# A routed feed-forward with a gated time mix: the padding transfer ahead of the output weight's, the places of expert rows made two steps sooner, and four groups' shared parts ahead of the last sums

## The chip, the cores and the metric

The kernel runs on one core of a Trainium2 chip. The metric is the device time of one execution in microseconds; the median of three executions of the kernel before is 362.42 us (361.4 to 362.68). The profile is of one further execution, which took 361.68 us and has a span of 359.9 us; the remaining 1.8 us lie around the span.

## The reference

The input x is 4 sequences of 1024 rows with 256 channels, 4096 rows in all. A first layer norm gives xn. Two branches read it:

```
s   = xn + (R * (S * first + K) * V) @ Wo.T      # time mix: K, V, R are projections of a second norm
                                                 # of xn mixed with its previous row; S is a scan
                                                 # over the rows, S_t = S_(t-1) * decay + K_t
f   = shared expert (silu(xn Wg) * (xn Wu)) Wd
      + the two best of 8 experts of each row, each weighted
out = x + s * silu(f)
```

The two experts of a row are chosen by the sigmoid of 8 router logits. Each expert has an inner width of 128.

## The kernel before, in words

The rows are cut into 32 tiles of 128 rows, 4 tiles to a group, 8 groups. Everything is written out by hand for the five engines, with semaphores; each engine works its list in order. What is called a queue here is the list of one engine.

**Shared stage (to 60 us).** SyncE (SP) loads x, the weights of the experts and `wa` (the three projections of the time mix). ScalarE (ACT) and VectorE (DVE) split values into a high and a low part, TensorE (PE) transposes, and computes gate and up of the shared expert and the router logits. The products of gate and up stay in `h_all`.

**Order of the time mix (60 to 201 us).** DVE's `route` works out for each row the two places it takes in a list sorted by expert, `sorted_rows` in HBM, which has 71 tiles of 128 places. That list is first filled whole with a padding row by one DMA of SP, `sorted_rows<-pad_row` (L325). In SP's list this DMA stands behind the load of the output weight `wo_f` (L321), which waits until DVE has made the low parts of five experts, since `wo_f` takes the room of expert 4's staging. GpSimd (POOL) waits for the padding (`pads_out`) and the places (`places_set`, the last of which is DVE L790), and then scatters all 32 tiles twice (L454, 64 indirect DMAs, 8 per group). Between groups POOL also adds the output of the time mix into `rows` (`add_y`, L441): after the scatters of group 1 it adds group 0, after those of group 2 group 1, and after all scatters groups 6 and 7. Groups 2 to 5 are added by DVE (L1010). ACT copies group g's output into `y_new` (`copy_y`, L616) for POOL; there is one `y_new`, so the copy of group 1 waits until POOL has added group 0 (`s_set`), and PE's next transposes (L1186, in `z_transposes`) wait in `y_read` for this copy. PE's projections are L1221; DVE scans (L993), mixes (L950) and multiplies (L975, L979).

**Expert stage (201 to 308 us).** 71 sorted tiles go through a pipeline of four steps: in step s PE transposes tile s, computes gate and up of tile s-1, transposes the product of tile s-2 and makes the down product of tile s-3. DVE in step s makes the low part of tile s (L1046), the product of tile s-1 (L1052), the low part of the product of tile s-2 (L1056), the row numbers `dest` of tile s-3 from two columns that travel with each row (L1066), and copies every second tile's result (L1071; ACT copies the others, L700). POOL scatters each result by `dest` into `expert_rows` (L466). `xring`, `yring` and `dest` have 8 slots each: DVE's `dest` of a tile waits until the scatter of the tile 8 before has landed (`yring_out`), and SP loads a new tile into an `xring` slot once the transposes and the `dest` of the old one are done (L336).

**The tail (308 us to the end).** SP loads back the two expert results of each row (L359, 1 MB per group, group 0 in four loads of a tile). For each tile PE adds in one PSUM area of 256 columns the shared expert's down product (`shared_part`, L1385) and the first result times its weight, a diagonal matrix (`first_part`, L1389). Each is shown as two records of a matmul. DVE then adds the second result (`gate_sum`, L1080, 4 instructions per group), ACT takes the silu (L709), DVE multiplies by `rows` (`gate_product`, L1089), POOL adds x (L479) and SP stores. DVE's order is sum 0, product 0, sum 1, sum 2, product 1, sum 3, product 2, and so on to sum 6, product 5, then the last group in two halves. Each product adds one to `gated_set`.

Group 0's areas are in four banks, the others' in two banks each, of the 8 there are. PE first makes shared parts of groups 0, 1 and 2 (L1385, some of them twice, 16 in all), while the scatters land. Then it goes through the groups: for group 3 and on it first waits for `gated_set` of at least g-3 (1 at least), and makes each tile's shared part right ahead of its first part.

Of the kernel before, what the change touches and what calls it, by code (L numbers as in the profile page):

```python
# [32 lines left out]
ALU = mybir.AluOpType  # L33
ACT = mybir.ActivationFunctionType
AX = mybir.AxisListType
ds = bass.ds

P = 128
# [6 lines left out]
GT = GROUP // P  # L45
# [66 lines left out]
def gated_time_mix_kernel(nc, x, vectors, bias, router, wo, wr_wv_wk, expert_w, out):  # L112
# [6 lines left out]
    with ExitStack() as ctx:  # L119
# [176 lines left out]

        def group_banks(g):

            if g == 0:
                return bank[:, 0:GT, 0:C]  # L300
            at_ = 2 * ((g + 1) % 4)
            return bank[:, at_:at_ + 2, :].rearrange("p b (t c) -> p (b t) c", c=C)

        def sum_of(g, t):
# [3 lines left out]
        @block.sync  # L308
        def _(sp):
            for c, (start_, end) in enumerate(CHUNKS):  # L310
                sp.dma_start(rows[:, start_:end, 0:C], x_tiles[:, start_:end, :]).then_inc(x_in[c], 16)
                if c == 0:
                    sp.dma_start(stage[:, SHARED, 0:EW - C], expert_w[:, SHARED, 0:EW - C]).then_inc(shared_in, 16)
            sp.dma_start(shared_down[:], expert_w[:, SHARED, EW - C:EW]).then_inc(shared_down_in, 16)
            for e in range(0, EXPERTS, 4):
                sp.dma_start(stage[:, e:e + 4], expert_w[:, e:e + 4]).then_inc(experts_in[e // 4], 16)
            sp.dma_start(wa[:], wr_wv_wk).then_inc(wa_in, 16)


            sp.wait_ge(experts_lo_set, 5)  # L320
            sp.dma_start(wo_f, wo).then_inc(attn_in, 16)  # L321

            sp.wait_ge(pad_set, 3)
            sp.wait_ge(wa_in, 16)
            sp.dma_start(sorted_rows.rearrange("(i p) c -> p i c", p=P),  # L325
                         pad_row[:].unsqueeze(1).to_broadcast([P, SORTED_TILES, ROW])).then_inc(pads_out, 16)


            for g in range(GROUPS):
                sp.wait_ge(scattered[g], 16 * TOPK * GT)  # L330

            def load_sorted(i, slot, reused):
                if reused:
                    sp.wait_ge(e_t_done, i - XRING + 1)
                    sp.wait_ge(dest_set, i - XRING + 1)
                sp.dma_start(xring[:, slot, :], sorted_rows[i * P:(i + 1) * P, :]).then_inc(xring_in[slot], 16)  # L336

            sp.wait_ge(r_done, 2 * GROUPS - 2)
            for r in range(XRING // 2):
                load_sorted(r, r, False)  # L340
            sp.wait_ge(v_done, 2 * GROUPS - 2)
            for r in range(XRING // 2, XRING):
                load_sorted(r, r, False)

            for k in range(GROUPS):
                for r in range(XRING):
                    if (k + 1) * XRING + r < SORTED_TILES:
                        load_sorted((k + 1) * XRING + r, r, True)
                if k == 0:
                    sp.wait_ge(s_set, by_pool(GROUPS))  # L350
                    sp.wait_ge(y_added, 2 * by_dve(GROUPS))
                sp.dma_start(x_of[k], x_tiles[:, k * GT:(k + 1) * GT, :]).then_inc(x_again_in, 16)


            for n in range(YRING):
                sp.wait_ge(yring_out[n], 16 * ((SORTED_TILES - n + YRING - 1) // YRING))

            def load_y(g, first_, tiles, landed):
                sp.dma_start(y_slots[g % 2][:, g // 2 % (Y_SLOTS // 2), first_:first_ + tiles],  # L359
                             expert_tiles[:, g * GT + first_:g * GT + first_ + tiles, :]).then_inc(landed, 16)  # L360

            sp.wait_ge(e_down_done, SORTED_TILES)
            for t in range(GT):
                load_y(0, t, 1, y_first[t])
            for g in range(1, GROUPS):
                if g >= Y_SLOTS:
                    sp.wait_ge(first_done, g - Y_SLOTS + 1)
                    sp.wait_ge(sum_set, g - Y_SLOTS + 1)
                load_y(g, 0, GT, y_in[g % Y_SLOTS])
            for g in range(GROUPS - 1):  # L370
                sp.wait_ge(out_set, g + 1)
                sp.dma_start(out_tiles[:, g * GT:(g + 1) * GT, :], x_of[g]).then_inc(out_out, 16)
            for half in range(2):
                first_ = (GROUPS - 1) * GT + 2 * half
                sp.wait_ge(last_out_set, half + 1)
                sp.dma_start(out_tiles[:, first_:first_ + 2, :],
                             x_of[GROUPS - 1][:, 2 * half:2 * half + 2]).then_inc(out_out, 16)
            sp.wait_ge(out_out, 16 * (GROUPS + 1))
# [437 lines left out]
        def _(dve):  # L816
# [221 lines left out]
            def step(s):  # L1038
                u = s

                def has(d):
                    return 0 <= s - d < SORTED_TILES

                if has(0):
                    dve.wait_ge(e_hi_set, s + 1)
                    nc.vector.tensor_tensor(in_lo[:, u % 2, 0:C], bank[:, u % 2, 0:C], f32(in_hi[:, u % 2, 0:C]),  # L1046
                                            ALU.subtract).then_inc(e_lo_set, 1)
                if has(1):
                    dve.wait_ge(e_silu_set, s)
                    if has(3):  # L1050
                        dve.wait_ge(e_ht_done, s - 2)
                    nc.vector.tensor_tensor(h_t[:, (u - 1) % 2, :], bank[:, 2 + (u - 1) % 2, INNER:2 * INNER],  # L1052
                                            silu_t[:, (u - 1) % 2, :], ALU.mult).then_inc(e_h_set, 1)
                if has(2):
                    dve.wait_ge(e_hhi_set, s - 1)
                    nc.vector.tensor_tensor(mid_lo[:, u % 2, 0:INNER], bank[:, 4 + u % 2, 0:INNER],  # L1056
                                            f32(mid_hi[:, u % 2, 0:INNER]), ALU.subtract).then_inc(e_hlo_set, 1)
                if has(3):
                    slot = (u - 3) % XRING

                    dve.wait_ge(xring_in[slot], 2 * (s - 3 - slot) + 16)
                    if has(3 + XRING):

                        dve.wait_ge(yring_out[slot], 2 * (s - 3 - slot))

                    nc.vector.scalar_tensor_tensor(dest[:, slot:slot + 1], xring[:, slot, C + 1:C + 2],  # L1066
                                                   my_place[:, ds(s - 3, 1)], xring[:, slot, C:C + 1],
                                                   ALU.is_equal, ALU.add).then_inc(dest_set, 1)
                if has(3) and (u - 3) % 2 == 1:
                    dve.wait_ge(e_down_done, s - 2)  # L1070
                    nc.vector.tensor_copy(yring[:, (u - 3) % YRING, :], bank[:, 7, 0:C]).then_inc(e_y_set[1], 1)  # L1071
# [51 lines left out]
        def _(pe):  # L1123
# [256 lines left out]
                elif t == 0:  # L1380
                    pe.wait_ge(y_in[g % Y_SLOTS], 16 if g % Y_SLOTS == 0 else 16 * (g // Y_SLOTS + 1))

            def shared_part(g, t, alone=False):
                tile = g * GT + t
                nc.tensor.matmul(sum_of(g, t), h_all[:, tile * P:(tile + 1) * P], shared_down[:], start=True, stop=alone)  # L1385

            def first_part(g, t):
                y_landed(g, t)
                mm = nc.tensor.matmul(sum_of(g, t), diagonals[:, g * GT + t, :],  # L1389
                                      y_slots[g % 2][:, g // 2 % (Y_SLOTS // 2), t, 0:C], start=False, stop=True)  # L1390
                if t == GT - 1 or g == GROUPS - 1 and t % 2 == 1:
                    mm.then_inc(first_done, 1)

# [1 line left out]

            pe.wait_ge(shared_down_in, 16)
            pe.wait_ge(diagonal_set, TILES)
            for turn in range(2):
                if turn == 0:
                    pe.wait_ge(e_lo_set, SORTED_TILES)  # L1400
                    pe.wait_ge(e_h_set, SORTED_TILES)
                for t in range(GT):
                    shared_part(0, t, turn == 0)
                if turn == 0:
                    pe.wait_ge(e_hlo_set, SORTED_TILES)
                    for b in range(2):
                        pe.wait_ge(e_y_set[b], (SORTED_TILES + 1 - b) // 2)
                for g in (1, 2):
                    for t in (0, 2):
                        shared_part(g, t, turn == 0)  # L1410
            for g in range(GROUPS):
                if g >= 3:
                    pe.wait_ge(gated_set, max(1, g - 3))
                for t in range(GT):
                    if g >= 3 or g >= 1 and t % 2 == 1:
                        shared_part(g, t)
                    first_part(g, t)


# [32 lines left out]
```

## Time and profile before

| | before |
|---|---|
| median of 3 executions | 362.42 us |
| profiled execution | 361.68 us, span 359.9 us |
| PE, DVE, ACT, POOL busy | 312.0, 272.6, 207.0, 183.7 us |
| PE's granted clock, mean | 0.943 of full |
| chain that ended last | PE 56%, DMA 14% (10% is the padding), DVE 8%, POOL 8%, ACT 6% |

The chain of waits is followed back from the last instruction; an engine's idle time off that chain costs nothing. A clock of 1.00 is 2.4 GHz, one of 0.50 is 1.2 GHz.

### The profile page before, as it was taken

The page shows a single profiled execution, that of the slowest core. Times are in us where ns is not written, and L with a number is a line of the kernel's source. Part 1 is how long each engine was busy: PE and PEld are TensorE (multiplying, and loading weights), DVE is VectorE, ACT ScalarE, POOL GpSimd, SP SyncE. Part 2 cuts the span into 40 slices and gives each one's busy share as a digit, 9 for nine tenths or more (in the row PEclk, how much of TensorE's full clock was granted, in tenths as well). Part 3 has the DMA queues.
Part 4 walks back from the last instruction along what each step waited for, and adds up shares of the span by engine and source line. Part 5 has one row for each costly group of instructions (what it writes and reads, how often), then busy time and mean ns, then how long its engine had stood idle before and what let it go on. Part 6 is the DMA issues. An engine that isn't in the chain of part 4 may idle for free.

```text
span 359.9 us, 6436 instructions
## 1 busy us (share of the span) xinstructions
PE 312.0 (87%) x1679; PEld 234.4 (65%) x1679; DVE 272.6 (76%) x725; ACT 207.0 (57%) x503; POOL 183.7 (51%) x194
## 2 busy tenths in 40 slices
PE   5597988875999399999998999999999999959950
PEld 5375666333645255555654899999999999728840
DVE  3887787999979369999997387888777877126890
ACT  3697787929562664674622677777777776112230
POOL 3214163000377887777762266666666666402670
PEclk9699899996999799999999999999999999979995
DMA  7970003999422222222224067777776675299953
GB/s 247 379 323 0 3 0 84 305 314 270 136 86 88 74 88 101 92 103 95 98 88 117 3 165 233 212 219 211 222 250 194 205 219 187 65 326 386 360 179 117
DMA packets 44097, 61.60 MB, mean 171 GB/s; under 512 B 4637, under 2 KB 35232, under 8 KB 43808
## 3 DMA queue, kind: packets, MB, share of 16 engines
q1 hardware_dynamic: 37152, 44.32, 40.7%
q0 software_dynamic: 6480, 16.85, 12.8%
q8 instruction: 16, 0.26, 0.3%
q14 instruction: 17, 0.14, 0.1%
q10 hardware_dynamic: 432, 0.02, 0.1%
HBM read 30.76 MB, written 31.33 MB: 173 GB/s over the span
## 4 chain that ended last, share of the span: by engine, by line
PE 56%; DMA 14%; DVE 8%; POOL 8%; ACT 6%; issue 5%; SPq 1%; ACTq 0%; POOLq 0%; DVEq 0%
PE bank L1221 11%; DMA sorted_rows<-pad_row 10%; PE bank L1128 9%; PE bank L1130 8%; PE bank L1129 8%; POOL sorted_rows L454 5%; PE bank L1339 5%; PE bank L1389 3%; ACT rows L497 3%; PE bank L1385 3%; PE bank L1358 2%; DMA wx_lo<-expert_rows 2%; PE bank L1140 2%; PE bank L1186 1%; DMA rows<-x 1%
## 5 line engine op out<-in xcount | busy, mean ns | idle before, releaser
L454 POOL DMA_INDIRECT sorted_rows<-rows,place x64 | 68.9, 1077 | 56.3 <-DMA sorted_rows<-pad_row 37.4
L466 POOL DMA_INDIRECT expert_rows<-scratch,dest x71 | 69.9, 985 | 37.8 <-issue 21.4
L1221 PE MATMUL bank<-scratch,wa 128*128 128x512 f32 x96 | 46.7, 632 | 3.0 <-DVE scratch L950 2.0
L1128 PE MATMUL bank<-wx_hi,in_hi 128*128 x142 | 46.2, 326 | 0.3 <-DVE in_lo L1046 0.3
L1046 DVE TENSOR_TENSOR in_lo<-bank,in_hi 128x256 fp32r<-128x256 f32 x71 | 30.0, 423 | 13.3 <-ACT in_hi L683 11.9
L1130 PE MATMUL bank<-wx_hi,in_lo 128*128 x142 | 40.0, 282 | 0.0
L1129 PE MATMUL bank<-wx_lo,in_hi 128*128 x142 | 39.9, 281 | 0.0
L1221 PEld LDWEIGHTS bank<-scratch,wa 128*128 128x128 f32 x96 | 18.7, 205 | 23.7 <-issue 21.2
L688 ACT ACTIVATE scratch<-bank 128x128 f32<-128x128 f32 x71 | 19.7, 278 | 23.8 <-PE bank L1130 23.8
L1221 PE MATMUL bank<-xring,wa 128*128 128x512 f32 x64 | 29.7, 596 | 1.9 <-ACT scratch L609 1.2
L1052 DVE TENSOR_TENSOR scratch<-bank,scratch 128x128 f32<-128x128 f32 x71 | 20.7, 292 | 13.0 <-ACT scratch L688 6.8
L683 ACT CAST in_hi<-bank 128x256 fp32r<-128x256 f32 x71 | 26.7, 376 | 6.8 <-PE bank L1339 6.5
L1339 PE MATMUL bank<-ident,xring 128*128 128x128 f32 x142 | 27.5, 276 | 0.8 <-issue 0.2
L1128 PEld LDWEIGHTS bank<-wx_hi,in_hi 128*128 128x128 f32 x142 | 26.7, 188 | 1.9 <-issue 1.0
L709 ACT ACTIVATE bank<-bank 128x1024 f32<-128x1024 f32 (+1 forms) x9 | 8.2, 913 | 32.7 <-DVE bank L1080 32.7
L1129 PEld LDWEIGHTS bank<-wx_lo,in_hi 128*128 128x128 f32 x142 | 26.9, 190 | 0.0
L1130 PEld LDWEIGHTS bank<-wx_hi,in_lo 128*128 128x128 f32 x142 | 26.7, 188 | 0.0
L1128 PE MATMUL bank<-wx_hi,mid_hi 128*128 x71 | 26.0, 366 | 0.2 <-DVE mid_lo L1056 0.2
L404 POOL TENSOR_TENSOR rstd<-tmp_a,rstd 128x4 f32<-128x4 f32 x8 | 8.7, 1093 | 33.2 <-DVE tmp_a L855 33.2
L479 POOL TENSOR_TENSOR scratch<-scratch,rows 128x1024 f32<-128x1024 f32 x5 | 10.9, 2175 | 22.6 <-DVE rows L1089 22.6
L1385 PE MATMUL bank<-shared_down,h_all 128*128 128x256 f32 x80 | 21.8, 386 | 0.0
L1221 PEld LDWEIGHTS bank<-xring,wa 128*128 128x128 f32 x64 | 11.6, 190 | 14.7 <-issue 13.6
(197 smaller groups left out, 859.8 us busy)
## 6 DMA issues: line engine op xcount, KB each, us to landing
sorted_rows<-pad_row SPq DMA_DIRECT2D x1, 9159.0 KB, 34.5
xring<-sorted_rows SPq DMA_DIRECT2D x71, 129.0 KB, 2.6
rows<-x SPq DMA_DIRECT2D x8, 512.0 KB, 7.9
wx_lo<-expert_rows SPq DMA_DIRECT2D x4, 1024.0 KB, 11.7
scratch<-expert_w SPq DMA_DIRECT2D x2, 1536.0 KB, 12.0
wx_hi<-expert_rows SPq DMA_DIRECT2D x3, 1024.0 KB, 14.5
scratch<-x SPq DMA_DIRECT2D x5, 512.0 KB
out<-scratch SPq DMA_DIRECT2D x5, 512.0 KB, 5.7
```

The source lines that it names most:

```text
L454: nc.gpsimd.indirect_dma_start(sorted_rows, bass.IndirectOffsetOnAxis(ap=place[:, t:t + 1], axis=0), rows[:, t, :], None).then_inc(scatter ...
L466: nc.gpsimd.indirect_dma_start(expert_rows, bass.IndirectOffsetOnAxis(ap=dest[:, r:r + 1], axis=0), yring[:, r % YRING, :], None, bounds_c ...
L683: nc.scalar.copy(in_hi[:, u % 2, 0:C], bank[:, u % 2, 0:C]).then_inc(e_hi_set, 1)
L688: nc.scalar.activation(silu_t[:, (u - 1) % 2, :], bank[:, 2 + (u - 1) % 2, 0:INNER], ACT.Silu).then_inc(e_silu_set, 1)
L1046: nc.vector.tensor_tensor(in_lo[:, u % 2, 0:C], bank[:, u % 2, 0:C], f32(in_hi[:, u % 2, 0:C]), ALU.subtract).then_inc(e_lo_set, 1)
L1052: nc.vector.tensor_tensor(h_t[:, (u - 1) % 2, :], bank[:, 2 + (u - 1) % 2, INNER:2 * INNER], silu_t[:, (u - 1) % 2, :], ALU.mult).then_inc ...
L1128: nc.tensor.matmul(out_ap, hi_l, hi_r, start=first_, stop=False)
L1129: nc.tensor.matmul(out_ap, hi_l, lo_r, start=False, stop=False)
L1130: return nc.tensor.matmul(out_ap, lo_l, hi_r, start=False, stop=last_)
L1221: mm = nc.tensor.matmul(bank[:, bank_no, :], wa[:, w, k, d * P:(d + 1) * P], mixed[:, k * GROUP:(k + 1) * GROUP], start=k == 0, stop=k == ...
L1339: mm = nc.tensor.transpose(bank[:, u % 2, k * P:(k + 1) * P], xring[:, slot, k * P:(k + 1) * P], ident[:])
L1385: nc.tensor.matmul(sum_of(g, t), h_all[:, tile * P:(tile + 1) * P], shared_down[:], start=True, stop=alone)
```

## The change

Three edits. SP issues the padding ahead of the load of `wo`. DVE makes `dest` of tile s-1 in step s, right behind the product of tile s-1 and ahead of the low part of tile s-2, where it made that of tile s-3 at the end. In the tail all groups have two banks, PE makes the shared parts of groups 0 to 3 ahead of the first parts, and those of group g+3 behind the first parts of group g, once `gated_set` is g. DVE's order in the tail is unchanged.

```diff
         def group_banks(g):
-            if g == 0:
-                return bank[:, 0:GT, 0:C]
-            at_ = 2 * ((g + 1) % 4)
+            at_ = 2 * (g % 4)
...
-            sp.wait_ge(experts_lo_set, 5)
-            sp.dma_start(wo_f, wo).then_inc(attn_in, 16)
             sp.wait_ge(pad_set, 3)
             sp.wait_ge(wa_in, 16)
             sp.dma_start(sorted_rows.rearrange("(i p) c -> p i c", p=P),
                          pad_row[:].unsqueeze(1).to_broadcast([P, SORTED_TILES, ROW])).then_inc(pads_out, 16)
+            sp.wait_ge(experts_lo_set, 5)
+            sp.dma_start(wo_f, wo).then_inc(attn_in, 16)
...
                     nc.vector.tensor_tensor(h_t[:, (u - 1) % 2, :], bank[:, 2 + (u - 1) % 2, INNER:2 * INNER],
                                             silu_t[:, (u - 1) % 2, :], ALU.mult).then_inc(e_h_set, 1)
+                    slot = (u - 1) % XRING
+                    dve.wait_ge(xring_in[slot], 2 * (s - 1 - slot) + 16)
+                    if has(1 + XRING):
+                        dve.wait_ge(yring_out[slot], 2 * (s - 1 - slot))
+                    nc.vector.scalar_tensor_tensor(dest[:, slot:slot + 1], xring[:, slot, C + 1:C + 2],
+                                                   my_place[:, ds(s - 1, 1)], xring[:, slot, C:C + 1],
+                                                   ALU.is_equal, ALU.add).then_inc(dest_set, 1)
...
-                if has(3):
-                    slot = (u - 3) % XRING
...
-            def shared_part(g, t, alone=False):
+            def shared_parts(g):
+                for t in range(GT):
+                    tile = g * GT + t
+                    nc.tensor.matmul(sum_of(g, t), h_all[:, tile * P:(tile + 1) * P], shared_down[:],
+                                     start=t % 2 == 0, stop=False)
...
+            pe.wait_ge(e_lo_set, SORTED_TILES)
+            shared_parts(0)
+            pe.wait_ge(e_h_set, SORTED_TILES)
+            shared_parts(1)
+            pe.wait_ge(e_hlo_set, SORTED_TILES)
+            shared_parts(2)
+            for b in range(2):
+                pe.wait_ge(e_y_set[b], (SORTED_TILES + 1 - b) // 2)
+            shared_parts(3)
             for g in range(GROUPS):
-                if g >= 3:
-                    pe.wait_ge(gated_set, max(1, g - 3))
                 for t in range(GT):
-                    if g >= 3 or g >= 1 and t % 2 == 1:
-                        shared_part(g, t)
                     first_part(g, t)
+                if g >= 1 and g + 3 < GROUPS:
+                    pe.wait_ge(gated_set, g)
+                    shared_parts(g + 3)
```

## Rows read from the trace of the kernel before

**Rows 1.** Timeline of DVE (first row) and POOL: start us, us, what [idle before, releaser].

```profile
80.75 0.19 DVE L790 TENSOR_SCALAR rows<-my_place 128x32 f32<-128x32 f32 x1
...
94.56 1.24 POOL L454 DMA_INDIRECT sorted_rows<-rows,place  x1 [37.38 <-DMA sorted_rows<-pad_row]
...
117.71 2.19 POOL L441 TENSOR_TENSOR rows<-scratch,rows 128x1024 f32<-128x1024 f32 x1
```

**Rows 2.** Timeline of ACT: copies of groups 0 and 1.

```profile
99.01 0.58 ACT L616 COPY scratch<-bank 128x512 f32<-128x512 f32 x1
...
119.98 0.58 ACT L616 COPY scratch<-bank 128x512 f32<-128x512 f32 x1 [9.43 <-POOL rows L441]
```

**Rows 3.** Timeline of PE: projection, stalled and undisturbed transposes, last output.

```profile
65.98 3.67 PE L1221 MATMUL bank<-scratch,wa 128*128 128x512 f32 x8 [0.96 <-DVE h_all L880]
...
122.81 1.97 PE L1186 MATMUL bank<-ident,diagonals 128*128 128x128 f32 x8 [6.39 <-ACT scratch L616]
...
153.91 1.04 PE L1186 MATMUL bank<-ident,diagonals 128*128 128x128 f32 x8
...
197.04 3.72 PE L1235 MATMUL bank<-scratch 128*128 128x256 f32 x16 [1.35 <-DVE scratch L979]
```

**Rows 4.** Windows: length; busy us of PE, loads, DVE, ACT, POOL; clock, DMA.

```profile
116.00:123.00 7.00, 0.61 (x2) 0.19 (x2) 1.60 (x3) 3.02 (x6) 5.90 (x6) 0.85 0.17 61
...
154.00:168.00 14.00, 14.00 (x57) 8.22 (x56) 13.74 (x21) 8.93 (x16) 10.67 (x11) 1.00 0.26 94
...
204.00:306.00 102.00, 101.15 (x826) 97.02 (x825) 81.03 (x308) 73.37 (x273) 65.65 (x67) 1.00 0.68 205
```

**Rows 5.** Timeline of DVE in the tail.

```profile
323.67 1.23 DVE L1089 TENSOR_TENSOR rows<-bank,rows 128x1024 f32<-128x1024 f32 x1 [1.07 <-ACT bank L709]
...
329.55 1.66 DVE L1080 SCALAR_TENSOR_TENSOR bank<-wx_hi,weight,bank 128x256 f32<-128x256 f32 x4 [0.93 <-PE bank L1389]
331.13 1.22 DVE L1089 TENSOR_TENSOR rows<-bank,rows 128x1024 f32<-128x1024 f32 x1
...
343.37 1.67 DVE L1080 SCALAR_TENSOR_TENSOR bank<-wx_hi,weight,bank 128x256 f32<-128x256 f32 x4 [0.66 <-PE bank L1389]
```

**Rows 6.** DMA issues: count, KB each, us from issue to landing.

```profile
sorted_rows<-pad_row SPq DMA_DIRECT2D x1, 9159.0 KB, 34.5
...
wa<-wr_wv_wk SPq DMA_DIRECT2D x1, 768.0 KB, 14.9
...
scratch<-wo SPq DMA_DIRECT2D x1, 256.0 KB, 3.2
```

**Rows 7.** Timeline of SP's queue.

```profile
11.62 0.43 SPq L317 DMA_DIRECT2D wa<-wr_wv_wk  x1
59.30 0.33 SPq L321 DMA_DIRECT2D scratch<-wo  x1
59.74 0.38 SPq L325 DMA_DIRECT2D sorted_rows<-pad_row  x1
```

**Rows 8.** Timeline of DVE: scans of groups 3 and 5.

```profile
129.82 2.45 DVE L993 TENSOR_TENSOR_SCAN scratch<-decay,last_s,bank 128x512 f32<-128x512 f32 x2 [3.16 <-PE bank L1221]
...
158.51 2.44 DVE L993 TENSOR_TENSOR_SCAN scratch<-decay,last_s,bank 128x512 f32<-128x512 f32 x2
```

**Rows 9.** `dest` by line, 210 to 300 us; landing of POOL's scatters.

```profile
L1066 DVE SCALAR_TENSOR_TENSOR dest<-xring,my_place 128x1 uint32<-128x1 f32 x61 | 12.8, 210 | 0.1
...
DMA to landing us min/median/max: 2.1/3.0/4.0
```

**Rows 10.** Timeline of PE in the tail.

```profile
307.99 7.07 PE L1385 MATMUL bank<-shared_down,h_all 128*128 128x256 f32 x32
...
322.57 1.22 PE L1389 MATMUL bank<-wx_lo,diagonals 128*128 128x256 f32 x2 [1.77 <-DMA wx_lo<-expert_rows]
...
325.90 0.59 PE L1385 MATMUL bank<-shared_down,h_all 128*128 128x256 f32 x2
```

**Rows 11.** A window of the tail, columns as in rows 4.

```profile
316.00:320.00 4.00, 2.31 (x6) 1.02 (x6) 0.00 (x0) 0.00 (x0) 0.00 (x0) 0.85 0.82 247
```

More of the change, by code:

```diff
@@ L1057, in step @@
                                             f32(mid_hi[:, u % 2, 0:INNER]), ALU.subtract).then_inc(e_hlo_set, 1)
-                if has(3):
-                    slot = (u - 3) % XRING
[L1061 to L1068, printed above, removed]
                 if has(3) and (u - 3) % 2 == 1:
@@ L1381, in y_landed @@
                     pe.wait_ge(y_in[g % Y_SLOTS], 16 if g % Y_SLOTS == 0 else 16 * (g // Y_SLOTS + 1))
-            def shared_part(g, t, alone=False):
-                tile = g * GT + t
-                nc.tensor.matmul(sum_of(g, t), h_all[:, tile * P:(tile + 1) * P], shared_down[:], start=True, stop=alone)
+            def shared_parts(g):
[3 more added lines that the diff above has]
+                                     start=t % 2 == 0, stop=False)
             def first_part(g, t):
@@ L1389, in first_part @@
                 mm = nc.tensor.matmul(sum_of(g, t), diagonals[:, g * GT + t, :],
-                                      y_slots[g % 2][:, g // 2 % (Y_SLOTS // 2), t, 0:C], start=False, stop=True)
+                                      y_slots[g % 2][:, g // 2 % (Y_SLOTS // 2), t, 0:C], start=False, stop=t % 2 == 1)
                 if t == GT - 1 or g == GROUPS - 1 and t % 2 == 1:
@@ L1397, in _ @@
             pe.wait_ge(diagonal_set, TILES)
[L1398 to L1401, printed above, removed]
-                for t in range(GT):
[L1403 to L1411, printed above, removed]
-                if g >= 3:
-                    pe.wait_ge(gated_set, max(1, g - 3))
-                for t in range(GT):
-                    if g >= 3 or g >= 1 and t % 2 == 1:
-                        shared_part(g, t)
+            pe.wait_ge(e_lo_set, SORTED_TILES)
[7 more added lines that the diff above has]
+            shared_parts(3)
+            for g in range(GROUPS):
+                for t in range(GT):
                     first_part(g, t)
+                if g >= 1 and g + 3 < GROUPS:
+                    pe.wait_ge(gated_set, g)
+                    shared_parts(g + 3)
 def kernel(**inputs):
```

## The prediction

> **What bounds the kernel now.** I read the summary of the chain of waits first (10% of the span is the padding DMA), then the timelines of the engines in the three places that the diff touches. POOL sits idle for 37.38 us before its first scatter, released by the padding [rows 1]. Idle time of POOL alone costs nothing, so the question is who waits for POOL. The reader is to see it in three rows in line. POOL adds group 0 of the time mix only at 117.71, behind 16 scatters that began at 94.56 [rows 1]. ACT's copy of group 1 stands still for 9.43 us until then [rows 2]. PE's next transposes stand idle for 6.39 us behind that copy [rows 3]. Later in the time mix PE and DVE are both full: 14.00 and 13.74 us of a stretch of 14.00 [rows 4]. The expert stage is PE's: 101.15 busy of 102.00 us at clock 1.00, DVE 81.03 [rows 4]. In the tail DVE waits for PE ahead of every group sum, 0.66 us before the last whole one [rows 5].
>
> **Edit 1, padding first.** `wa` is issued at 11.62 and lands 14.9 us later, at 26.5; the padding then goes out instead of at 59.74, and lands 34.5 us later, at 61.0 instead of 94.3 [rows 6, 7]. POOL now opens by the places, which DVE finishes at 80.94 (80.75 + 0.19) [rows 1], so the first scatter starts at 81.2, 13.4 us sooner. The 16 scatters up to `add_y` took 117.71 - 94.56 = 23.15 us, so the addition starts at 104.35 and ends at 106.55. It needs ACT's copies of group 0, which end at 99.6 [rows 2]. ACT was ready for the copy of group 1 at 119.98 - 9.43 = 110.55, so it no longer waits. PE starts its transposes at 122.81 - 6.39 = 116.42.
>
> The stall costs more than its idle time, since the clock fell in it, to 0.85 in the mean over 116 to 123 [rows 4]: the transposes took 1.97 where undisturbed ones took 1.04 [rows 3]. From the transposes to DVE's scan it was 129.82 - 122.81 = 7.01 us; in the undisturbed group 5 it is 158.51 - 153.91 = 4.60 [rows 3, 8]. The scan so comes at 116.42 + 4.60 = 121.02, 8.8 us sooner. From there DVE is as full as in the stretch of rows 4, so the shift is kept to the end of the stage. I take -8.8. Bounds: -6.4 if only PE's idle time goes; -9.4 if all behind ACT's copy comes sooner by the whole of ACT's idle time.
>
> What else moves: the `wo` load now stands behind the padding in SP's list. It still goes out at 59.3, when its own wait ends [rows 7], and PE wants it at 65.98 [rows 3]. The padding leaves the DMA engines at 61.0, and 3.2 us more [rows 6] make 64.3, so 1.7 us are left and I cost it at nothing. Were it later by its 3.2 us again, 1.5 us would be lost. The Trainium skill (DMA: Bandwidth & Descriptors, section "Queues, rings and completion order") says that on each DMA engine one issuing engine's descriptors are consumed in ring order, which speaks against the change, as the load must wait for the padding. By that rule it lands at 64.3, without it at 62.5; both are ahead of 65.98, and no row of the kernel before has the two in this order. The loads of `xring`, which wait for the last scatter, get sooner too, but PE wants the first only after its last projection.
>
> **Edit 2, `dest` two steps sooner.** Nothing is added: 71 instructions of 0.21 us before and after. A step takes 90/61 = 1.48 us [rows 9] and is PE's [rows 4]. The low part behind `dest` comes up to 0.21 us later, and PE asks for it only in its next step. The new wait is for the scatter of the tile 8 before; behind it stand DVE's low part and copy, and PE waits for these. That scatter has its result in step s+3; give it one step, 1.48, to start, and at most 4.0 to land [rows 9]: 5.5 us. `dest` asks for it six steps later, 8.9 us. So it is met with 3.4 us to spare, where it had 6.4. Had it to wait, each of the 63 steps that reuse a slot would pay the lack. At the end of the stage results and not places come last, so no more than one `dest` of 0.21 is gained. I take 0, bounds -0.2 to +0.2.
>
> **Edit 3, the tail.** Up to 322.57 nothing moves: 16 shared parts before and after, 7.07 us [rows 10], over before the results land. Then PE has the shared parts of groups 0 to 3 behind it, 8 fewer in the way. But those of groups 4 to 7 stand behind the first parts of groups 1 to 4, each behind a wait for `gated_set` of g, that is the product of group g-1. On DVE that product stands behind the sum of group g, and that sum needs the first parts of group g. From group 2 on PE stops after its first parts until DVE has made a sum and a product, and only then makes the shared parts and the next group's first parts, for which DVE in turn waits. Step by step:
>
> 7.07 us for 32 records less the last one's end of 0.17 is a pitch of 0.216. Group 1's first parts are 8 records from 322.57, done at 325.9 by the pace of the 8 that stood there [rows 10]. `gated_set` is 1 at 324.90 (323.67 + 1.23 [rows 5]), so shared 4 runs to 327.6 and first 2 to 329.5, as before: sum 2 at 329.55, product 1 from 331.13 to 332.35 [rows 5]. Now the lockstep. A turn is PE's 16 records, 3.46 + 0.17, DVE's 1.58 + 1.22 (from a sum's start to the product's, and the product [rows 5]), and 0.2 for hand-overs: 6.6 us. It comes three times, behind products 1, 2 and 3, so sum 5 starts at 332.35 + 3 x 6.6 - 2.8 = 349.35. First 6 and 7 follow on PE without a wait, 1.73 each, so DVE is full from there: product 4, then sum 6 at 349.35 + 2.8 = 352.1, where it was 343.37 [rows 5]. That is +8.7. What follows on DVE stays as it is, and so does the store behind it.
>
> Then the clock. In each turn PE is idle for 3.0 us. Over 316 to 320 PE was busy for 2.31 of 4.00 us, and the clock fell within it, mean 0.85 [rows 11]. A gap of 1.35 us ahead of the last output left it high: 16 records took 3.72, a pitch near 0.22 [rows 3]. With the clock low, 8 records took 325.90 - 322.57 = 3.33 us instead of 1.73, so 1.6 us were lost before it rose [rows 10]. Three gaps with zero to three falls make 0 to 4.8 us. I take half, 2.4: 3.0 us are longer than the gap that kept the clock, but each has 3.6 us of full work on both sides. Edit 3: +8.7 + 2.4 = +11.1, bounds +8.7 and +13.5.
>
> **Sum** against the profiled execution's 361.68: -8.8 + 0 + 11.1 = +2.3, so 364.0. That execution lay 0.7 below the median of the runs, so the median is forecast at 364.7.
>
> **Rivals** (times as medians).
>
> The clock falls in all three gaps: 367.1. The Trainium skill (TensorE: Matmul & The Clock Gate, section "HAM oscillation — how this bites in real kernels") tells of a kernel in which each burst of matmuls is followed by a wait and each next burst starts at the low clock, and so speaks against this change. For it: the fall within 316 to 320 [rows 11]. Against: bursts of 3.6 us. 0.16. It falls in none: 362.3, or 361.7 with the larger gain of edit 1. 0.16.
>
> Edit 1 brings only the idle time, -6.4, as something else takes over (ACT, which would have copies, sets and mixes in a row): 367.1, or with no and three falls 364.7 to 369.5. Against it: ACT is busy for 8.93 of 14.00 us in the undisturbed stretch [rows 4]. 0.10. Or edit 1 gives nothing, since something not seen holds POOL back: 373.5. 0.04.
>
> The other side: no lockstep. If the wait for `gated_set` were always met when PE gets there, the 8 parts of lead would take PE off the tail's path, and DVE would set it with 2.8 us a group. From sum 2 to sum 6 that is 4 x 2.8 = 11.2 instead of 343.37 - 329.55 = 13.8 [rows 5], so -2.6, and with edit 1 -11.4: 351. It is decided by whether product 1 is done before first 2 ends. For it speaks only that the wait is met for group 1; against it DVE's order, in which product g-1 follows sum g. 0.10, and 0.03 for a gain that I have overlooked.
>
> **How the numbers follow.** The forecast with one or two falls, 363.9 to 365.5, has 0.41. Within 0.5% (360.6 to 364.2, about what a measurement of this kernel can tell from no change) lie the case of no fall, 0.16, and 0.20 of the forecast's own: 0.36. Slower: the other 0.21, 0.16 and 0.14, together 0.51. Faster: 0.13. The range, 360.5 to 370, leaves out the faster cases and the one where edit 1 gives nothing. The likeliest case with every number of falls and the bounds of edit 1 has 361.7 to 369.5.
>
> **What would show it.** POOL's first scatter at 81, released by DVE; no idle time of 6 us on PE near 116; the scan of group 3 at 121. Expert steps of 1.48 us still. In the tail PE idle for about 3 us three times, released by DVE's product L1089, and DVE's group sums 6.6 us apart instead of 3.45. I am wrong if those gaps are missing, if the stretch from the first sum to the end isn't at least 8 us longer, or if a new wait stands in the time mix.

## The result, and the profile after

The changed kernel takes 367.75 us, median of four runs (366.43 to 368.46), against 362.55 (361.4 to 363.11) before: a ratio of 1.0143, with a 95% interval of 1.0105 to 1.0182. It is slower by 5.2 us. The profiled execution has a span of 366.1 us, 6.2 more than before. The forecast was 364.7 and slower, so the sign was right and the size too small: 2.3 us of loss were summed where 5.2 us (medians) and 6.2 us (spans) are measured. 367.75 lies inside the stated range of 360.5 to 370.

The front of the kernel first. SP's queue and two DMA issues of the changed kernel (issue: count, KB, us to landing) answer to [rows 6, 7]:

```profile
26.61 0.38 SPq L319 DMA_DIRECT2D sorted_rows<-pad_row  x1
59.28 0.33 SPq L323 DMA_DIRECT2D scratch<-wo  x1
...
sorted_rows<-pad_row SPq DMA_DIRECT2D x1, 9159.0 KB, 33.8
...
scratch<-wo SPq DMA_DIRECT2D x1, 256.0 KB, 3.3
```

The padding leaves at 26.6 and has landed at 60.4; the output weight lands 3.3 us after its issue, at 62.6, and PE's first projection starts at 65.95, as before. So the later place of the `wo` load cost nothing.

Timelines of POOL and DVE in the changed kernel, and in the last three lines of ACT and PE (start us, us, what, [idle before, releaser]) answer to [rows 1, 3, 8]:

```profile
81.77 1.24 POOL L451 DMA_INDIRECT sorted_rows<-rows,place  x1 [24.60 <-issue]
...
102.81 2.19 POOL L438 TENSOR_TENSOR rows<-scratch,rows 128x1024 f32<-128x1024 f32 x1
...
102.59 2.96 DVE L976 TENSOR_TENSOR scratch<-scratch 128x512 f32<-128x512 f32 x1
...
109.49 2.33 DVE L990 TENSOR_TENSOR_SCAN scratch<-decay,bank 128x512 f32<-128x512 f32 x2
...
116.85 2.18 POOL L438 TENSOR_TENSOR rows<-scratch,rows 128x1024 f32<-128x1024 f32 x1 [1.22 <-ACT scratch L613]
...
117.62 0.69 DVE L972 TENSOR_TENSOR scratch<-scratch,bank 128x512 f32<-128x512 f32 x1 [0.63 <-PE bank L1214]
118.34 1.24 DVE L976 TENSOR_TENSOR scratch<-scratch 128x512 f32<-128x512 f32 x1
...
123.65 2.45 DVE L990 TENSOR_TENSOR_SCAN scratch<-decay,last_s,bank 128x512 f32<-128x512 f32 x2
...
105.59 0.62 ACT L600 CAST mid_hi<-scratch 128x512 fp32r<-128x512 f32 x1 [4.19 <-DVE scratch L976]
...
112.41 1.96 PE L1214 MATMUL bank<-xring,wa 128*128 128x512 f32 x4 [1.49 <-ACT scratch L606]
...
119.06 1.04 PE L1179 MATMUL bank<-ident,diagonals 128*128 128x128 f32 x8
```

POOL opens at 81.77 (forecast 81.2) and adds group 0 at 102.81 (104.35), and PE's 6.39 us of idle time are gone. But look at DVE's multiply L976 (L979 in the kernel before): 2.96 us where it takes 0.69. It starts at 102.59, just ahead of POOL's addition, and ends at 105.55, 0.55 us after it. The same happens beside the addition of group 1: L976 at 118.34 takes 1.24 us and ends 0.55 us after it. Between the two starts a multiply of the same size, L972 at 117.62, which reads one operand from PSUM (`bank`): it runs within that addition from end to end and takes its 0.69 us. The last three lines are the way from the multiply at 102.59 to PE: ACT stands 4.19 us for it, and PE then stands 1.49 us for ACT ahead of a projection of group 2, before it comes to the transposes of group 3. The scan of group 3 comes at 123.65, 6.2 us sooner than [rows 8] had it and not 8.8.

The tail, where the loss is. DVE in the changed kernel, from group 2's sum on, answers to [rows 5]; L1073 are the group sums, L1082 the products:

```profile
323.86 1.66 DVE L1073 SCALAR_TENSOR_TENSOR bank<-wx_hi,weight,bank 128x256 f32<-128x256 f32 x4 [2.54 <-PE bank L1385]
325.44 1.22 DVE L1082 TENSOR_TENSOR rows<-bank,rows 128x1024 f32<-128x1024 f32 x1
332.15 1.66 DVE L1073 SCALAR_TENSOR_TENSOR bank<-wx_lo,weight,bank 128x256 f32<-128x256 f32 x4 [5.50 <-PE bank L1385]
...
340.26 1.66 DVE L1073 SCALAR_TENSOR_TENSOR bank<-wx_hi,weight,bank 128x256 f32<-128x256 f32 x4 [5.32 <-PE bank L1385]
...
346.87 1.67 DVE L1073 SCALAR_TENSOR_TENSOR bank<-wx_lo,weight,bank 128x256 f32<-128x256 f32 x4 [3.81 <-PE bank L1385]
...
349.57 1.65 DVE L1073 SCALAR_TENSOR_TENSOR bank<-wx_hi,weight,bank 128x256 f32<-128x256 f32 x4
```

and PE in the changed kernel (L1380 shared parts, L1385 first parts), to [rows 10]:

```profile
321.94 1.89 PE L1385 MATMUL bank<-wx_hi,diagonals 128*128 128x256 f32 x8
326.71 2.71 PE L1380 MATMUL bank<-shared_down,h_all 128*128 128x256 f32 x8 [2.88 <-DVE rows L1082]
329.21 2.90 PE L1385 MATMUL bank<-wx_lo,diagonals 128*128 128x256 f32 x8
335.00 3.50 PE L1380 MATMUL bank<-shared_down,h_all 128*128 128x256 f32 x8 [2.88 <-DVE rows L1082]
...
343.11 1.99 PE L1380 MATMUL bank<-shared_down,h_all 128*128 128x256 f32 x8 [2.88 <-DVE rows L1082]
```

Both engines now wait for each other in turn. PE idles 2.88 us three times, each time released by DVE's product; DVE idles 5.5, 5.3 and 3.8 us, each time released by PE. The sums of groups 2 to 5 lie 8.29, 8.11 and 6.61 us apart, where they were 3.45. The first two turns are longer than the third because the clock fell in the gaps: PE's 8 records take 2.71, 2.90 and 3.50 us there, and 1.99 in the third. Windows of the changed kernel, columns as in [rows 4]:

```profile
324.00:328.00 4.00, 1.29 (x6) 1.12 (x7) 2.65 (x5) 1.01 (x1) 1.27 (x1) 0.98 1.06 390
328.00:332.00 4.00, 4.00 (x12) 3.02 (x10) 0.00 (x0) 0.00 (x0) 0.91 (x1) 0.59 1.06 385
...
340.00:344.00 4.00, 1.12 (x6) 0.82 (x5) 2.79 (x5) 1.01 (x1) 0.87 (x1) 1.00 0.00 0
344.00:348.00 4.00, 4.00 (x21) 3.51 (x20) 1.13 (x3) 0.00 (x0) 1.31 (x1) 1.00 0.39 131
```

The book of the span: PE starts the 16 shared parts of the tail at 301.56 instead of 307.99 (-6.4); sum 2 follows 22.30 us later instead of 21.56 (+0.7); and from sum 2 to sum 6 it is 25.71 us instead of 13.82 (+11.9). Together +6.2, the difference of the spans.

### The profile page after: what moved, and what is told of

Read it like the earlier page. It is cut to its first block, busy times and chain, and to the rows that moved or that the text cites. A ratio compares the mean times of both kernels' runs of the same rounds, so it can differ in the third digit from the quotient of the medians.

```text
span 366.1 us, 6403 instructions
## 1 busy us (share of the span) xinstructions
PE 311.1 (85%) x1663; PEld 233.0 (64%) x1663; DVE 275.0 (75%) x725; ACT 207.0 (57%) x503; POOL 183.1 (50%) x194
## 4 chain that ended last, share of the span: by engine, by line
PE 66%; DVE 15%; ACT 6%; issue 5%; DMA 4%; POOL 2%; SPq 0%; ACTq 0%; DVEq 0%; POOLq 0%
PE bank L1214 18%; PE bank L1121 9%; PE bank L1123 9%; PE bank L1122 8%; PE bank L1332 5%; PE bank L1385 3%; ACT rows L494 3%; PE bank L1380 3%; DVE bank L1073 3%; PE bank L1133 2%; PE bank L1351 2%; DMA wx_lo<-expert_rows 2%; PE bank L1228 2%; DVE rows L1082 2%; PE bank L1179 1%
## 5 line engine op out<-in xcount | busy, mean ns | idle before, releaser
L1380 PE MATMUL bank<-shared_down,h_all 128*128 128x256 f32 x64 | 18.0, 439 | 8.7 <-DVE rows L1082 8.7
L600 ACT CAST mid_hi<-scratch 128x512 fp32r<-128x512 f32 x12 | 7.4, 618 | 25.4 <-DVE scratch L976 25.4
```

## The experiments

The kernel before had a median of 361.15 us beside e1 to e4, and of 362.62 beside e5 to e8, so ratios to it are compared.

| kernel | median, us | ratio to before (95%) | span |
|---|---|---|---|
| changed kernel | 367.75 | 1.0143 (1.0105 to 1.0182) | 366.1 |
| e1 padding first alone | 355.24 | 0.9837 (0.9808 to 0.9866) | 354.5 |
| e2 places sooner alone | 360.9 | 1.001 (0.9983 to 1.0037) | 359.7 |
| e3 tail alone | 375.38 | 1.0371 (1.0328 to 1.0414) | 375.2 |
| e4 changed kernel, PE busy in the gaps | 364.7 | 1.0096 (1.0071 to 1.0121) | 362.8 |
| e5 changed kernel, shared parts one group later | 353.92 | 0.9758 (0.9729 to 0.9788) | 352.3 |
| e6 padding first, DVE adds groups 0 to 5 | 353.56 | 0.9751 (0.9721 to 0.9782) | 351.0 |
| e7 padding first, POOL's addition beside the scan | 353.44 | 0.9738 (0.9708 to 0.9769) | 352.1 |
| e8 all together | 350.79 | 0.9675 (0.9642 to 0.9708) | 348.1 |

**The three edits, each alone.** e1, e2 and e3 are the kernel before with one edit of the diff each.

> The kernel before with edit 1 alone. Theory: POOL's first scatter moves from 94.6 to 81.8 us, PE's 6.4 us of idle time at 116 goes, but POOL's addition of group 0 now runs while DVE is in the same stretch, and DVE's product L979 (nominal 0.69) is held up until the addition ends, near 3 us; so the gain is 6 to 7.5 us, 355 to 356.5. Rival A, the prediction's sum: 8.8 us, 353.7, and L979 stays at 0.69. Rival B: the gain in the changed kernel came from something else and this one is within 0.5% of before.

> The kernel before with edit 2 alone. Theory: no difference, within 1 us of before, expert steps of 1.48 us. Rival: dest standing ahead of the low part costs PE a share in each of 71 steps; 0.05 us a step would be 3.6 us slower.

> The kernel before with edit 3 alone. Theory: the three lockstep turns are there, 6.6 us each at full clock and up to 8.3 us where the clock falls: 8.7 us slower without falls, 11.9 with them as in the changed kernel: 371 to 375. Rival: edit 3 costs less than 8 us alone, and the changed kernel's longer tail comes from the other edits.

Edit 1 alone gains 5.9 us (1.6%), edit 2 nothing that can be measured, edit 3 alone costs 13.4 us (3.7%). The 13.4 us are more than the 8.7 to 11.9 expected of e3. In e1 the same collision stands as in the changed kernel, POOL and DVE of e1:

```profile
102.93 2.18 POOL L441 TENSOR_TENSOR rows<-scratch,rows 128x1024 f32<-128x1024 f32 x1
...
102.77 2.91 DVE L979 TENSOR_TENSOR scratch<-scratch 128x512 f32<-128x512 f32 x1
```

So the gain of edit 1, 5.9 us, is just under the 6 to 7.5 expected of e1. Its interval, 4.8 to 6.9 us, leaves out the 8.8 of the sum, here without any of the other edits. e2's expert stage is as full as before: 89.02 of 90.00 us of PE between 210 and 300, against 89.22. But in e2 POOL and DVE happened to meet in the old place of the addition, where the kernel before shows 0.69 us for the multiply at 115.53:

```profile
116.24 2.19 POOL L441 TENSOR_TENSOR rows<-scratch,rows 128x1024 f32<-128x1024 f32 x1
...
116.62 2.38 DVE L979 TENSOR_TENSOR scratch<-scratch 128x512 f32<-128x512 f32 x1
...
130.18 1.27 DVE L997 COPY last_s<-scratch 128x2 f32<-128x2 f32 x1
```

Here the addition began first, and the multiply again ends 0.57 us after it. ACT was waiting for the addition, and PE for ACT, and DVE later waited 2.19 us for ACT, so it cost nothing there. The last line is a small copy with one SBUF operand, which takes 0.17 us alone. It stands beside POOL's addition of group 1 (129.20 to 131.41) and ends with it.

e3 shows the lockstep with the old front, DVE of e3:

```profile
329.75 1.66 DVE L1077 SCALAR_TENSOR_TENSOR bank<-wx_hi,weight,bank 128x256 f32<-128x256 f32 x4 [2.22 <-PE bank L1389]
...
338.04 1.67 DVE L1077 SCALAR_TENSOR_TENSOR bank<-wx_lo,weight,bank 128x256 f32<-128x256 f32 x4 [5.50 <-PE bank L1389]
...
347.67 1.66 DVE L1077 SCALAR_TENSOR_TENSOR bank<-wx_hi,weight,bank 128x256 f32<-128x256 f32 x4 [6.84 <-PE bank L1389]
...
355.92 1.67 DVE L1077 SCALAR_TENSOR_TENSOR bank<-wx_lo,weight,bank 128x256 f32<-128x256 f32 x4 [5.45 <-PE bank L1389]
```

The turns are 8.29, 9.63 and 8.25 us: all three gaps lost clock in this execution, one of them more than I had allowed for. The parts do not quite add up: -5.9 and +13.4 make +7.5, and the whole was 5.2 slower. The clock may be the difference: over the three turns 3.2 us were lost to it in the changed kernel's profile and 6.4 in e3's. That is one execution of each, so for the timed runs it isn't shown.

**Lockstep and clock apart.** e4 fills the gaps with work, so that the waits stay and the clock does not fall. Shared parts of groups 3, 4 and 5 are made twice, the second time between the first parts of group g and the wait:

```diff
                 for t in range(GT):
                     first_part(g, t)
+                if 2 <= g <= 4:
+                    shared_parts(g + 1)
                 if g >= 1 and g + 3 < GROUPS:
                     pe.wait_ge(gated_set, g)
                     shared_parts(g + 3)
```

> The changed kernel in which PE, instead of idling behind the first parts of groups 2, 3 and 4, makes the shared parts of the next group a second time (8 records, 1.7 us, inside the gap of 2.9 us) before it waits. Theory: the waits are the same, but the clock stays at 1.00, the turns are 6.6 us each instead of 8.3, 8.1 and 6.6, and the kernel is about 3.2 us faster than the changed one: 364.5. Rival A: the clock has no part, the turns stay and the time is that of the changed kernel, 367.7, or up to 1 us more for the added work. Rival B: the repeats stand in DVE's way (they push the shared parts behind the wait): slower than the changed kernel by up to 3 x 1.7 = 5 us.

PE and DVE of e4:

```profile
323.57 1.89 PE L1380 MATMUL bank<-shared_down,h_all 128*128 128x256 f32 x8
326.62 2.00 PE L1380 MATMUL bank<-shared_down,h_all 128*128 128x256 f32 x8 [1.16 <-DVE rows L1082]
...
323.77 1.66 DVE L1073 SCALAR_TENSOR_TENSOR bank<-wx_hi,weight,bank 128x256 f32<-128x256 f32 x4 [2.41 <-PE bank L1385]
...
330.38 1.66 DVE L1073 SCALAR_TENSOR_TENSOR bank<-wx_lo,weight,bank 128x256 f32<-128x256 f32 x4 [3.81 <-PE bank L1385]
...
336.98 1.66 DVE L1073 SCALAR_TENSOR_TENSOR bank<-wx_hi,weight,bank 128x256 f32<-128x256 f32 x4 [3.81 <-PE bank L1385]
```

The turns are 6.61, 6.60 and 6.60 us, at clock 1.00, with gaps of 1.16 us. The span is 3.3 us shorter than the changed kernel's, and the turns give 3.2 of it. By the ratios of the timed runs it is 1.7 us (1.0143 against 1.0096), with intervals that overlap, so the timed runs alone do not settle it. The mean granted clock of every one of them fits: 0.946 or 0.947 in e4, 0.938 to 0.943 in the changed kernel. So the lockstep itself is 8.7 us or so, and the clock added 3.2 in the profiled execution of the changed kernel.

**Is it the wait or its place?** e5 keeps the wait for the same product ahead of the same shared parts, and puts both behind one more group's first parts:

```diff
-                if g >= 1 and g + 3 < GROUPS:
-                    pe.wait_ge(gated_set, g)
-                    shared_parts(g + 3)
+                if g >= 2 and g + 2 < GROUPS:
+                    pe.wait_ge(gated_set, g - 1)
+                    shared_parts(g + 2)
```

> The changed kernel with the shared parts of group g+3 one place later in PE's list: behind the first parts of group g+1 instead of group g, with the same wait for gated_set of g. Theory (the lockstep is a matter of order alone): the product that PE waits for is then finished while PE makes first parts, PE never stops, group sums are 3.45 us apart, and sum 6 starts near 336 instead of 349.6: 13.7 us faster than the changed kernel, 353 to 354.5. Rival: the wait itself or the four-bank start costs the time, not the place; then this one keeps most of it and is over 362.

DVE and PE of e5:

```profile
321.97 1.66 DVE L1073 SCALAR_TENSOR_TENSOR bank<-wx_hi,weight,bank 128x256 f32<-128x256 f32 x4 [0.65 <-PE bank L1385]
...
325.42 1.66 DVE L1073 SCALAR_TENSOR_TENSOR bank<-wx_lo,weight,bank 128x256 f32<-128x256 f32 x4 [0.67 <-PE bank L1385]
...
335.78 1.66 DVE L1073 SCALAR_TENSOR_TENSOR bank<-wx_hi,weight,bank 128x256 f32<-128x256 f32 x4 [0.66 <-PE bank L1385]
...
321.76 1.89 PE L1380 MATMUL bank<-shared_down,h_all 128*128 128x256 f32 x8
323.49 1.89 PE L1385 MATMUL bank<-wx_lo,diagonals 128*128 128x256 f32 x8
```

PE has no gap, sums are 3.45 us apart, sum 6 starts at 335.78 instead of 349.57, and the kernel is 13.9 us faster than the changed one (0.9758 against 1.0143 of 362). The place alone made the loss. Against padding first alone (0.9837) e5 is 2.9 us faster (0.0079 of 362; intervals apart): edit 3 in this order is a gain. The traces put it at 2.2 us of span, 1.8 of them ahead of sum 2. From group 1's first parts to sum 2 it is 6.13 us in e5 and 7.97 in e1, which has 8 records of shared parts more to make there.

**The collision of DVE and POOL.** e6 and e7 are e1 with POOL's addition out of the multiply's way, in two different manners:

```diff
# e6
-BY_DVE = range(2, 6)
+BY_DVE = range(0, 6)
# e7, in POOL's add_y
                 pool.wait_ge(y_copied, 2 * by_pool(g + 1))
+                if g == 0:
+                    pool.wait_ge(mix_v_set, 6)
```

> The kernel before with edit 1, and the outputs of groups 0 and 1 added by DVE as those of 2 to 5 are, so that POOL reads nothing beside DVE in this stage. Theory (DVE's product with two SBUF inputs is held up while POOL's addition runs): the product of 2.9 us is 0.69, the one of 1.2 too, DVE gets 2 x 1.27 us of work, most of it in idle time: 1 to 2 us faster than padding first alone (355.2), 353.2 to 354.2. Rival: DVE is full here, so the additions cost their own 2.5 us: 356.5 to 357.7.

> The kernel before with edit 1, POOL's addition of group 0 made to wait until DVE has finished the mixture of group 2, so that it runs beside DVE's scan, which reads PSUM. Theory: the addition is 2.2 us and the scan keeps its 2.3, the product keeps 0.69 instead of 2.9; the scan of group 2 starts 1.5 us sooner than with padding first alone, and the kernel is 1.5 us faster, 353.7. Rival: any POOL addition slows any DVE instruction beside it: the scan takes up to 2 us longer, no gain, 355.2; or the later addition makes ACT's copy wait again, slower than 355.2.

DVE of e6:

```profile
100.45 1.28 DVE L1010 TENSOR_TENSOR rows<-bank,rows 128x512 f32<-128x512 f32 x2
102.57 0.69 DVE L979 TENSOR_TENSOR scratch<-scratch 128x512 f32<-128x512 f32 x1
...
121.89 2.45 DVE L993 TENSOR_TENSOR_SCAN scratch<-decay,last_s,bank 128x512 f32<-128x512 f32 x2
```

POOL and DVE of e7 (its lines are two further on):

```profile
108.52 2.18 POOL L443 TENSOR_TENSOR rows<-scratch,rows 128x1024 f32<-128x1024 f32 x1 [5.23 <-DVE xring L952]
...
103.23 0.69 DVE L981 TENSOR_TENSOR scratch<-scratch 128x512 f32<-128x512 f32 x1
...
108.54 2.33 DVE L995 TENSOR_TENSOR_SCAN scratch<-decay,bank 128x512 f32<-128x512 f32 x2 [0.20 <-PE bank L1223]
```

In e7 the same addition runs beside DVE's scan, start to end, and neither is slower: 2.18 and 2.33 us. The addition of group 1 does the same beside the scan of group 3 (2.19 and 2.45 us). The multiply, now alone, is 0.69. The rival that any POOL addition slows any DVE instruction is out, and so is the one that DVE's own additions cost their 2.5 us. Both kernels beat e1 by 3.1 and 3.6 us by ratio (0.9751 and 0.9738 against 0.9837) and by 1.7 and 1.8 us by median; the scan of group 3 comes at 121.89 and 122.58 instead of e1's 123.77. The traces separate what the collision cost. From the scan of group 1 to that of group 3 it is 30.45 us in the changed kernel and 30.40 in e1, but 28.71 in e6, 28.74 in e7 and 28.72 in e8: 1.7 us. PE's 1.49 us ahead of the projection at 112.41 are gone in e6, where ACT stands 2.42 us for the multiply and not 4.19. What the ratios show beyond the 1.7 us is not in this stretch. Some of it is in the tail: from group 1's first parts to sum 2 e1 needs 7.97 us, e6 7.04 and e7 7.17, with a clock over 296 to 320 of 0.88, 0.93 and 0.93. Why the clock was higher there is open.

The Trainium skill (SBUF — State Buffer, section "Who interferes with whom") says that VectorE and GpSimd share one pair of SBUF ports that is locked for a whole instruction, and that a VectorE instruction with two SBUF inputs contends with a GpSimd instruction that reads SBUF, while one with at most one SBUF input, outside the modes that use two ports, does not. The multiplies agree with it: L976 (L979) reads two SBUF operands and stood for 2.96, 2.91 and 2.38 us, while L972 and the scan take their other operand from PSUM and were untouched. The copy of 128x2 with one SBUF operand was held up, for 1.27 us in e2; whether it runs in such a mode the traces don't show. One thing does not fit a lock held for a whole instruction: by the records the multiply of 0.69 us had begun 0.22 us (changed kernel) and 0.16 us (e1) ahead of the addition and was held up all the same.

**All together.** e8 has e5's order and e6's additions, and PE repeats shared parts of group 3 while the results of groups 0 and 1 land:

```diff
                 for t in range(GT):
                     first_part(g, t)
+                    if g == 0 and t % 2 == 1:
+                        shared_parts(3, True, range(t - 1, t + 1))
+                if g == 0:
+                    shared_parts(3)
```

> The changed kernel with three further edits: the order of e5; DVE adds groups 0 and 1; and while the results of groups 0 and 1 land PE repeats shared parts of group 3 (12 records x 2, overwritten by the last) to keep the clock. Theory: the tail's sums 3.45 us apart from a start at full clock, sum 6 some 2 us sooner than in e5, and 1 to 2 us from the additions: 350 to 351.5. Rivals: the loads bind the tail (2.7 us a group and the stores between them), then no more than 1 us comes from the clock, 352; or the repeats delay the first sums, over 353.

PE and DVE of e8:

```profile
310.19 2.75 PE L1380 MATMUL bank<-shared_down,h_all 128*128 128x256 f32 x12
312.97 1.99 PE L1385 MATMUL bank<-wx_lo,diagonals 128*128 128x256 f32 x8
315.69 1.99 PE L1385 MATMUL bank<-wx_hi,diagonals 128*128 128x256 f32 x8 [0.72 <-DMA wx_hi<-expert_rows]
...
120.55 2.45 DVE L990 TENSOR_TENSOR_SCAN scratch<-decay,last_s,bank 128x512 f32<-128x512 f32 x2
```

It is the fastest, 350.79 us, 3.2% below the kernel before. The first parts of group 1 take 1.99 us instead of 3.78 in the changed kernel; the load is now what group 2's wait for, 0.72 us. Sum 6 starts 4.25 us sooner than in e5, and 2.92 of these are there at the start of the tail. The scan of group 3 stands at 120.55, where the prediction had 121.02 for a kernel without the collision. e6, also without it, has 121.89, so the agreement is in part that of one execution.

## Why the prediction came out as it did

**Front, edit 1: -8.8 forecast, -6.4 measured at the start of the tail.** The chain was right up to ACT's copy: padding out at 26.6 (26.5), first scatter at 81.8 (81.2), addition at 102.8 (104.35), ACT's copy of group 1 and PE's transposes of group 3 without a wait of their own. The step that failed is the 116.42 in "116.42 + 4.60": it took PE's start of group 3 as if nothing on DVE ahead of it moved. The transposes started at 119.06; the 4.60 held, with 4.59 to the scan at 123.65. The scan of group 2 came at 109.49 instead of 106.83, 2.7 us later than before. Of these, 1.1 us are there already at the scan of group 1 (93.20 against 92.13): the clock rose later after a low stretch at 83 us (over 90 to 94 us it was 0.71 in the changed kernel and 0.99 before). The 12 projections there took 7.09 us before and 8.21 in the changed kernel. What makes the difference stays open. In the same code they took 7.40 and 7.23 us in e2 and e3, with the padding in its old place, and with padding first 8.05 to 8.39 in e1, e4, e5 and e7, but 7.37 in e6 and 7.02 in e8. So it may belong to edit 1 or to the single execution. The other 1.6 us are the multiply that stood for 2.96 us; e1 shows it with edit 1 alone, and e6 and e7 take it away. I had counted what POOL's addition waits for and who waits for it, and not what it runs beside. In the kernel before it ran while DVE was idle in the stall that edit 1 removes: the stall was the cover. That the tail starts 6.4 us sooner, the prediction's low bound, is chance. The bound stood for PE's idle time alone with the clock's loss kept, but at 119.06 the transposes took 1.04 us, so that loss was won back and other time lost.

**The moved `wo` load: nothing forecast, nothing found.** It landed at 62.6, 3.3 us after its issue. The padding ended at 60.4, 1.1 us after the load's issue. The padding's end and a further 3.2 us, as the prediction summed it, would be 63.6, and the load landed 1.0 us before that. So about 1 us of its 3.3 ran beside the padding's last 1.1 us. Whether the ring order was kept these rows don't show, and a load issued further ahead of the padding's end was not tried.

**Edit 2: 0 forecast, 1.001 measured.** Right, with e2 alone. The landing times of the scatters stayed under the 8.9 us that the new wait allows (4.2 at most in e2), and PE stayed full.

**The lockstep: +8.7 forecast.** Right in mechanism, in place and in size. Three gaps of 2.88 us (3.0 forecast), released by the product; turns of 6.6 us where the clock holds, as e4 shows to the hundredth three times. e5 shows that the place of the wait is the cause. The rival of no lockstep, with 351, is out. Its pace was wrong too: in e5, where PE never waits, the sums are 3.45 us apart and not 2.8, since PE still makes 16 records a group.

**The clock: +2.4 forecast, with 0 to 4.8 as bounds.** Measured 3.2 in the three turns of the changed kernel (8.29 + 8.11 + 6.61 less 3 x 6.6), and 0.7 more before sum 2, where group 1's first parts and the shared parts behind them ran longer at the low clock. So it was under-sized by 1.5 us in the profiled execution. In e3 it was 6.4 in the three turns, more than the upper bound of 4.8: a turn can lose 3.0 us (9.63 against 6.6), as in that turn the low stretch lasted through most of the 16 records (3.78 and 3.18 us for 8 and 8). The bound of 1.6 us a gap was read from a stretch of only 8 records.

**The sum.** -6.4 + 0 + 0.7 + 8.7 + 3.2 = +6.2 of the span, against -8.8 + 0 + 8.7 + 2.4 = +2.3. Two errors of the same sign, 2.4 us in the front and 1.5 in the tail, made the 3.9 of difference. Two of the terms were large and opposite, and the forecast rested on their small difference. Two rivals named 367.1, nearer to the 367.75 measured, and neither is what happened: the clock did not fall in the third gap, and in the front PE stood for ACT only because ACT had stood for DVE's multiply.

## What to carry to other kernels

When an engine's wait is moved ahead of another engine's work in an in-order list, write down the cycle: here PE's wait for a product stood ahead of the first parts that the next product needs, and one place later in the list it cost nothing. When a stall goes, look not only at what is late next but at what used to run inside the stall; a GpSimd addition that was free beside an idle VectorE stops a multiply of two SBUF operands, and is free again beside a scan that reads PSUM. And work repeated by TensorE in a gap that can't be closed kept the clock behind it, which was worth 3.2 us in e4's profile.

## What the runs showed of the hardware

A VectorE multiply with two SBUF operands that started 0.2 us ahead of a GpSimd addition was held up too (2.96 and 2.91 us), not only those that started 0.4 us (2.38 us) and 1.5 us (1.24 us) behind it; in all four it ended 0.5 to 0.6 us after the addition by the records. A multiply with one operand in PSUM (0.69 us) and a scan of PSUM data (2.33 us) beside the same addition kept their times. A copy of 128x2 with one SBUF operand did not (1.27 us instead of 0.17). The records can't say whether GpSimd's start as shown is its real one. Behind gaps of 2.88 us in PE's work the clock was low in five of six cases (two of three in the changed kernel, three of three in e3), and behind gaps of 1.16 us in none of three (e4).
